# Product-key retrieval of a two-layer decoder: half units, pair sums on TensorE, one batch of exp and one of Silu per token tile

## The chip, the core and the metric

The kernel runs on one core of a Trainium2 chip. Its engines are TensorE (PE, with its weight loads shown apart as PEld), VectorE (DVE), ScalarE (ACT), GpSimd (POOL) and SyncE (SP, which issues DMAs). The metric is the device time of one execution in microseconds, as the median of several runs.

## What is computed

The kernel is a whole decoder of two layers on 1024 tokens of width 256. The change lies in one stage, the retrieval feed-forward of layer 0. Cut to it, the reference is:

```python
h = einsum('btc,pc->btp', silu(x @ W_up.T + b_up), W_down) + b_down     # 128 wide
q = (h @ W_q.T) as [2 sides, tokens, 8 heads, 64]
sim = einsum('pbthn,hkpn->pbthk', q, keys)            # 45 similarities per side and head
scores, idx = top_k(sim, 8)                            # per side
all_scores = scores[0][..., :, None] + scores[1][..., None, :]
sc, pk = top_k(all_scores, 8)                          # 8 best of 64 pairs
indices = ix * 45 + iy of those
z = einsum('btd,bthkd->bthk', h, down_embed[indices])
z = silu(z * softmax(sc))
out = einsum('bthk,bthkd->btd', z, up_embed[indices])
x = x + out
```

## The kernel before

No row of a table is gathered. `weigh_experts` works on all 45 x 45 = 2025 experts (PAIRS) in dense form and masks all but the chosen 8. The 1024 tokens are 8 tiles (NT) of 128; a tile has 8 heads, and one head of one tile is a unit (64 units of 128 x 2025 fp32). `r.hT` is the state h transposed, `r.to_sims` maps it to the 2 x 360 similarities, `r.down` and `r.up` are the two embedding tables. `private_state`, the function before, makes `r.hT`.

For each unit four engines work one after the other, tied by semaphores. GpSimd adds the two sides' similarities into one of five buffers of pair sums (L631; two of the five are the memory of `xT` and `ctxT`). ScalarE takes exp of the sum less the head's maximum into a slot of the ring `w` (L703, 10 slots). VectorE keeps those whose pair sum reaches the eighth best of the head (`mask`, L766) and multiplies by the softmax's scale and by `z`, the projection on all 2025 rows of `down` that lies in PSUM (`weigh`, L775). ScalarE takes Silu (L711). TensorE turns the unit in 16 blocks of 128 tokens x 128 experts and adds the 8 heads up in PSUM as it does so (`head_sum`, L677). After 8 heads ScalarE copies the sum to `wT` (L729, L731), and TensorE multiplies by `up` (`output`, L653). Once per tile TensorE also makes `z` (`projections`, L645), VectorE finds the best keys (`choose`, L743 to L755), and adds the result to x (`residual`, L781). The similarities of all tiles (L664) are made at the stage's start.

The order on each engine is the order of the code. VectorE runs mask(u), weigh(u-1). ScalarE works in batches of 4 units: 4 Silus, 4 exps, and so on. `z` fills 4 of the 8 PSUM banks and `head_sum` the other 4. The stages before and after are apart from this one: each is a block that all engines leave together.

Of the kernel before, what the change touches and what calls it, by code (L numbers as in the profile page):

```python
# [15 lines left out]
P = 128  # L16
# [457 lines left out]
BATCH = 4  # L474
# [115 lines left out]
def weigh_experts(nc, sh, r):  # L590
# [4 lines left out]
    with ExitStack() as ctx:  # L595
        sb, ps, sem = scope(nc, ctx, "r2_")
        RING = 10
        sims = sb("sims", [P, NT, 2 * SIDE])
        pair_sum = sb("pair_sum", [P, 3, PAIRS])

        sums = [pair_sum[:, k, :] for k in range(3)] + [a[:, :, :].rearrange("p c n -> p (c n)")[:, 0:PAIRS] for a in (sh.xT, sh.ctxT)]
        SUMS = len(sums)
        w = sb("w", [P, RING, PAIRS])
# [3 lines left out]
        kept = sb("kept", [P, 2, HEADS_R, TOP])  # L607
        neg_max = sb("neg_max", [P, 2, HEADS_R])
        below_max = sb("below_max", [P, HEADS_R, TOP])
        kept_exp = sb("kept_exp", [P, HEADS_R, TOP])  # L610
        scale = sb("scale", [P, 2, HEADS_R])
        head_sum = ps("head_sum", [P, 4, HALF])
        z = ps("z", [P, 4, HALF])
        sims_ready, sims_copied, z_ready = sem("sims_ready"), sem("sims_copied"), sem("z_ready")
        best_ready, kept_ready, scale_ready = sem("best_ready"), sem("kept_ready"), sem("scale_ready")
        summed_pairs, exp_done, masked, weighted, silu_done, summed = (
            sem("summed_pairs"), sem("exp_done"), sem("masked"), sem("weighted"), sem("silu_done"), sem("summed"))
        wT_copied, out_ready, out_added = sem("wT_copied"), sem("out_ready"), sem("out_added")
        block = ctx.enter_context(nc.Block())

        @block.gpsimd
        def _(pool):
            for u in range(UNITS):
                t, h = divmod(u, HEADS_R)
                if h == 0:
                    pool.wait_ge(sims_copied, t + 1)
                if u >= SUMS:
                    pool.wait_ge(masked, u - SUMS + 1)
                a = sims[:, t, h * KEYS:(h + 1) * KEYS].rearrange("p (a o) -> p a o", o=1)
                b = sims[:, t, SIDE + h * KEYS:SIDE + (h + 1) * KEYS].rearrange("p (o b) -> p o b", o=1)  # L630
                nc.gpsimd.tensor_tensor(sums[u % SUMS].rearrange("p (a b) -> p a b", b=KEYS),  # L631
                                        a.broadcast_to([P, KEYS, KEYS]), b.broadcast_to([P, KEYS, KEYS]),
                                        ALU.add).then_inc(summed_pairs, 1)
            norm_pool(nc, pool, sh.ln, sh.ln.norms + 1)
# [1294 lines left out]
```

## Time and profile before

| | before |
|---|---|
| median of 3 runs | 1270.38 us (1269.29 to 1270.54) |
| profiled execution: its own time, and the span of its trace | 1268.92 us, 1267.1 us |
| busy over the span: PE, DVE, ACT, POOL | 978.5, 852.1, 598.8, 466.5 us |
| retrieval stage, from the first similarity product (208.76 us) to the last residual (661.67 us) | 453 us |

In the page's slices one digit is the busy share of a fortieth of the span (31.7 us) in tenths. In a group's row stand the line, the engine, the operation, the tensors, the count, the busy time, the mean of one in ns, and the idle time before them with what ended it. TensorE runs a product in fp32 as two instructions, so 1024 blocks of L677 are 2048 MATMULs, and such a MATMUL is called a pass here. A MATMUL's own duration contains the part that overlaps its neighbour; its pace is read from many in a row.

### The profile page before, as it was taken

The numbers are of one execution on the slowest core, as the hardware profiler recorded it, in microseconds if no ns is written. First come the engines' busy times: TensorE is split into PE (matmuls) and PEld (weight loads), VectorE is DVE, ScalarE is ACT, GpSimd is POOL, SyncE is SP. The second block draws the span as 40 slices with busy tenths as digits, with TensorE's granted clock in tenths as the row PEclk, the third lists the DMA queues.
The fourth block names the chain that finished last, engine by engine and source line by source line (L and its number), as shares of the span: only waits on it lengthen the run. The fifth ranks groups of instructions, "written<-read, shape, count | busy, mean of one in ns | idle before, by whom it ended". The sixth has DMA issues, their size and how long they took to land. (4 is left out here: it accounts for less than half of the span.)

```text
span 1267.1 us, 14674 instructions
## 1 busy us (share of the span) xinstructions
PE 978.5 (77%) x5537; PEld 647.1 (51%) x5537; DVE 852.1 (67%) x1192; ACT 598.8 (47%) x693; POOL 466.5 (37%) x278
## 2 busy tenths in 40 slices
PE   5669897349878889798989666877888888676990
PEld 2334743138777778687873255442222232355770
DVE  4663303999999999999702566687888788342442
ACT  2113032675866876777600233258777767311220
POOL 1133003855555555555000022205555555231004
PEclk9769989569898899898998979795555555568995
DMA  3020020000000000000002000946877876214113
GB/s 116 1 67 1 5 100 1 0 1 1 1 1 1 1 1 1 1 1 1 1 1 88 1 1 1 333 107 121 154 150 150 142 159 135 58 46 156 64 51 116
DMA packets 155448, 73.95 MB, mean 58 GB/s; under 512 B 138813, under 2 KB 151297, under 8 KB 154178
## 3 DMA queue, kind: packets, MB, share of 16 engines
q1 hardware_dynamic: 153842, 68.81, 21.5%
q0 software_dynamic: 1536, 4.20, 1.1%
q8 instruction: 45, 0.74, 0.2%
q14 instruction: 25, 0.20, 0.1%
HBM read 27.90 MB, written 11.53 MB: 31 GB/s over the span
## 5 line engine op out<-in xcount | busy, mean ns | idle before, releaser
L677 PE MATMUL r_head_sum<-ident,r_w 128*128 128x128 f32 (+1 forms) x2048 | 243.3, 283 | 41.7 <-DVE x L781 22.5
L677 PEld LDWEIGHTS r_head_sum<-ident,r_w 128*128 128x128 f32 (+1 forms) x2048 | 241.7, 199 | 48.4 <-issue 48.2
L631 POOL TENSOR_TENSOR r_pair_sum<-r_sims 128x2025 f32<-128x2025 f32 x39 | 142.1, 3646 | 148.8 <-DVE r_w L766 93.4
L1357 POOL CAST c_rounded<-c_probs 128x1024 bf16<-128x1024 int16 x128 | 133.2, 1040 | 156.2 <-ACT c_probs L1416 156.2
L1416 ACT ACTIVATE c_probs<-c_scores,c_bias,c_q_scale 128x1024 int16<-128x1024 f32 x128 | 154.2, 1205 | 61.3 <-DVE c_bias L1429 52.4
L1427 DVE TENSOR_REDUCE c_neg_max<-c_scores 128x1 f32<-128x1024 f32 x128 | 155.5, 1215 | 17.0 <-PE c_scores L1368 16.7
L775 DVE SCALAR_TENSOR_TENSOR r_w<-r_w,r_scale,r_z 128x2025 f32<-128x2025 f32 x64 | 148.0, 2314 | 7.9 <-PE r_z L645 7.0
L1368 PE MATMUL c_scores<-c_kT,c_qT 64*128 64x512 bf16 x256 | 129.9, 612 | 17.8 <-ACT c_probs L1416 14.3
L766 DVE SCALAR_TENSOR_TENSOR r_w<-r_pair_sum,r_kept,r_w 128x2025 f32<-128x2025 f32 x39 | 130.6, 3350 | 2.3 <-ACT r_w L703 2.2
L711 ACT ACTIVATE r_w<-r_w 128x2025 f32<-128x2025 f32 x64 | 116.1, 1882 | 4.2 <-DVE r_w L775 4.1
L1378 PEld LDWEIGHTS c_mixed<-c_v,c_pT 128*128 128x128 bf16 x1024 | 37.1, 106 | 124.8 <-issue 118.7
L703 ACT ACTIVATE r_w<-r_pair_sum,r_neg_max 128x2025 f32<-128x2025 f32 x39 | 76.8, 1981 | 34.4 <-PE r_head_sum L677 24.0
L653 PE MATMUL r_head_sum<-r_up,r_wT 128*128 128x256 f32 (+1 forms) x256 | 62.5, 406 | 16.1 <-ACT r_wT L731 16.1
L118 POOL TENSOR_TENSOR ln_rstd<-ln_rstd,ln_minus_half 128x8 f32<-128x8 f32 x6 | 9.9, 1646 | 163.8 <-DVE ln_rstd L104 155.5
L1378 PE MATMUL c_mixed<-c_v,c_pT 128*128 128x16 bf16 x1024 | 48.0, 177 | 23.4 <-DVE c_o L1438 17.4
L653 PEld LDWEIGHTS r_head_sum<-r_up,r_wT 128*128 128x128 f32 (+1 forms) x256 | 51.5, 204 | 25.5 <-ACT r_wT L731 17.8
L645 PE MATMUL r_z<-r_down,r_hT 128*128 128x512 f32 (+1 forms) x64 | 36.9, 729 | 32.5 <-DVE r_w L775 32.5
L631 POOL TENSOR_TENSOR xT<-r_sims 128x2025 f32<-128x2025 f32 x13 | 49.2, 3781 | 30.4 <-DVE r_w L766 30.4
L1791 DVE TENSOR_TENSOR e_gated<-e_hidden,e_gated 128x176 f32<-128x176 f32 x40 | 13.7, 342 | 65.7 <-ACT e_gated L1785 65.7
L631 POOL TENSOR_TENSOR ctxT<-r_sims 128x2025 f32<-128x2025 f32 x12 | 45.5, 3792 | 27.6 <-DVE r_w L766 27.6
L1686 POOL DMA_INDIRECT e_row<-expert_rows,e_place x16 | 15.3, 958 | 100.3 <-DMA expert_rows<-e_made 95.7
L1736 PE MATMUL e_hidden<-ew_w,e_rowT 128*128 x128 | 43.2, 460 | 0.0
(275 smaller groups left out, 1559.8 us busy)
## 6 DMA issues: line engine op xcount, KB each, us to landing
ew_w<-in_w SPq DMA_DIRECT2D x2, 2992.0 KB, 14.2
sorted_rows<-ew_w SPq DMA_DIRECT2D x1, 4096.0 KB, 40.2
e_row<-sorted_rows SPq DMA_DIRECT2D x8, 512.0 KB, 8.3
expert_rows<-e_made SPq DMA_DIRECT2D x8, 512.0 KB, 2.9
ew_w<-in_w_near SPq DMA_DIRECT2D x1, 2176.0 KB, 24.1
ctxT<-in_ctxT SPq DMA_DIRECT2D x2, 1024.0 KB, 8.8
r_up<-in_up SPq DMA_DIRECT2D x1, 2048.0 KB, 10.1
c_pT<-c_rounded SPq DMA_TRANSPOSE x128, 2.8
```

What stands on the lines that cost most here:

```text
L631: nc.gpsimd.tensor_tensor(sums[u % SUMS].rearrange("p (a b) -> p a b", b=KEYS), a.broadcast_to([P, KEYS, KEYS]), b.broadcast_to([P, KEYS, ...
L653: last = nc.tensor.matmul(head_sum[:, 0, 0:D], wT[0:k, b, :], r.up[0:k, b, :], start=(b == 0), stop=(b == PB - 1))
L677: last = nc.tensor.matmul(head_sum[0:m, b // 4, (b % 4) * P:(b % 4 + 1) * P], w[:, u % RING, b * P:b * P + m], ident[:, :], start=(h == 0 ...
L703: nc.scalar.activation(w[:, u % RING, :], sums[u % SUMS], ACT.Exp, bias=neg_max[:, t % 2, h:h + 1]).then_inc(exp_done, 1)
L711: nc.scalar.activation(w[:, u % RING, :], w[:, u % RING, :], ACT.Silu).then_inc(silu_done, 1)
L766: nc.vector.scalar_tensor_tensor(w[:, u % RING, :], sums[u % SUMS], kept[:, t % 2, h, TOP - 1:TOP], w[:, u % RING, :], ALU.is_ge, ALU.mult ...
L775: nc.vector.scalar_tensor_tensor(w[:, u % RING, :], w[:, u % RING, :], scale[:, t % 2, h:h + 1], z[:, :, :].rearrange("p a b -> p (a b)")[ ...
L1357: nc.gpsimd.tensor_copy(rounded[:, u % ROUNDED, :], probs[:, u % RING, :]).then_inc(rounded_ready, 1)
L1368: last = nc.tensor.matmul(scores[:, u % SCORED, n, :], s.qT[at, h // 2, t * P:(t + 1) * P], s.kT[at, h // 2, n * HALF:(n + 1) * HALF], sta ...
L1378: last = nc.tensor.matmul(mixed[:, 0, h * HD_C:(h + 1) * HD_C], pT[:, u % TURNED, n, :], s.v[:, n, h * HD_C:(h + 1) * HD_C], start=(n == 0 ...
L1416: nc.scalar.activation(probs[:, u % RING, :], scores[:, u % SCORED, :, :].rearrange("p a b -> p (a b)"), ACT.Exp, bias=bias[:, t, h:h + 1] ...
L1427: chain.step(nc.vector.tensor_reduce(neg_max[:, t, h:h + 1], scores[:, u % SCORED, :, :].rearrange("p a b -> p (a b)"), AX.X, ALU.max, neg ...
```

## The change

The unit is cut in two: a left half of 1024 experts and a right half of 1001. A tile has 16 steps (STEPS): the 8 heads' left halves, then the 8 right ones. Per step:

- TensorE makes the pair sums in PSUM (`add_pairs`): the product of the head's 90 turned similarities (`simsT`) and a table `pick` of zeros and ones, 90 x 2025, that GpSimd writes at the stage's start. Two PSUM buffers of two banks (`pair`) hold them. To get `simsT`, TensorE turns the similarities (`turn_similar`) and VectorE copies them.
- ScalarE takes exp from PSUM into `w`, now 24 slots of 1024.
- VectorE compares the exponential with that of the eighth best (`least`) and multiplies by `z` in one instruction (`mask`), into one of 4 buffers of 1024 that lie in `xT` and `ctxT`.
- GpSimd multiplies this with the exponential.
- ScalarE takes Silu, with the softmax's scale as the scale of the activation.
- TensorE turns 8 blocks (`turn`), as before.

`z` and `head_sum` are made per half and take two banks each. VectorE, no longer ScalarE, copies `head_sum` to `wT` and the similarities out of PSUM.

The core of the diff:

```diff
-        RING = 10
...
+        RING = 24
+        ZM = 4
...
+        scratch = [a[:, c, :] for a in (sh.xT, sh.ctxT) for c in range(2)]
...
+            for u in range(NT * STEPS):
+                t, half, h, n = step(u)
+                pool.wait_ge(masked, u + 1)
+                nc.gpsimd.tensor_tensor(w[:, u % RING, 0:n], w[:, u % RING, 0:n], scratch[u % ZM][:, 0:n],
+                                        ALU.mult).then_inc(weighted, 1)
...
+            def similar(t):
+                if t >= 1:
+                    pe.wait_ge(exp_done, STEPS * t - 1)
...
+            def turn_similar(t):
+                pe.wait_ge(sims_copied, t + 1)
+                if t >= 1:
+                    pe.wait_ge(exp_done, STEPS * t)
...
+            def project(t, half):
+                if t + half >= 1:
+                    pe.wait_ge(masked, STEPS * t + HEADS_R * half)
...
+            def add_pairs(u):
+                t, half, h, n = step(u)
+                k = u % STEPS
+                if k < 2:
+                    pe.wait_ge(simsT_copied, t + 1)
+                else:
+                    pe.wait_ge(exp_done, u - 1)
+                lo = halves[half][0]
+                for j in range(2):
+                    m = min(HALF, n - j * HALF)
+                    last = nc.tensor.matmul(pair[:, k % 2, j, 0:m], simsT[:, h, :],
+                                            pick[:, lo + j * HALF:lo + j * HALF + m], start=True, stop=True)
+                last.then_inc(paired, 1)
+
+            def turn(u):
+                t, half, h, n = step(u)
+                pe.wait_ge(silu_done, u + 1)
...
+                if h == 0 and half == 1:
+                    pe.wait_ge(wT_copied, 2 * t + 1)
...
+                first = STEPS * t
+                for k in range(2, STEPS):
+                    add_pairs(first + k)
+                    if k == 4 and t >= 1:
+                        output(t - 1)
+                    if k == HEADS_R + 2:
+                        project(t, 1)
+                for k in range(STEPS):
+                    if t + 1 < NT:
+                        if k == 0:
+                            similar(t + 1)
+                        if k == 2:
+                            turn_similar(t + 1)
+                        if k == 4:
+                            project(t + 1, 0)
+                        if k == 7:
+                            add_pairs(first + STEPS)
+                            add_pairs(first + STEPS + 1)
+                    turn(first + k)
+            output(NT - 1)
...
             for t in range(NT):
...
+                exps(t)
+                silus(t)
...
-                nc.vector.scalar_tensor_tensor(w[:, u % RING, :], sums[u % SUMS], kept[:, t % 2, h, TOP - 1:TOP],
-                                               w[:, u % RING, :], ALU.is_ge, ALU.mult).then_inc(masked, 1)
...
+                if u >= ZM:
+                    dve.wait_ge(weighted, u - ZM + 1)
+                nc.vector.scalar_tensor_tensor(scratch[u % ZM][:, 0:n], w[:, u % RING, 0:n], least[:, t % 2, h:h + 1],
+                                               flat(z[:, :, :])[:, 0:n], ALU.is_ge, ALU.mult).then_inc(masked, 1)
...
+            for t in range(NT):
+                scales(t)
+                for k in range(STEPS):
+                    mask(STEPS * t + k)
+                    if t >= 1:
+                        if k == 1:
+                            copy_sum(t - 1, 1)
+                        if k == 6:
+                            residual(t - 1)
+                if t + 1 < NT:
+                    copy_similar(t + 1)
+                    choose(t + 1)
+                copy_sum(t, 0)
```

TensorE, kernel before, from the last block of one tile (`r_head_sum<-ident,r_w` is a turned block, `<-r_up,r_wT` the output product, `r_z` the projection):

```order
L677 MATMUL r_head_sum<-ident,r_w 105x128
L653 MATMUL r_head_sum<-r_up,r_wT 128x256 x16
L677 MATMUL r_head_sum<-ident,r_w 128x128 x15
L677 MATMUL r_head_sum<-ident,r_w 105x128
L677 MATMUL r_head_sum<-ident,r_w 128x128 x15
L677 MATMUL r_head_sum<-ident,r_w 105x128
L645 MATMUL r_z<-r_down,r_hT 128x512 x3
L645 MATMUL r_z<-r_down,r_hT 128x489
L677 MATMUL r_head_sum<-ident,r_w 128x128 x15
```

TensorE, changed kernel, the same place (`r_pair<-r_pick,r_simsT` is a pair sum):

```order
L717 MATMUL r_head_sum<-ident,r_w 105x128
L704 MATMUL r_pair<-r_pick,r_simsT 128x512 x6
L726 MATMUL r_head_sum<-r_up,r_wT 128x256 x16
L704 MATMUL r_pair<-r_pick,r_simsT 128x512 x7
L704 MATMUL r_pair<-r_pick,r_simsT 128x489
L704 MATMUL r_pair<-r_pick,r_simsT 128x512
L704 MATMUL r_pair<-r_pick,r_simsT 128x489
L704 MATMUL r_pair<-r_pick,r_simsT 128x512
L704 MATMUL r_pair<-r_pick,r_simsT 128x489
L690 MATMUL r_z<-r_down,r_hT 128x512
L690 MATMUL r_z<-r_down,r_hT 128x489
```

Between the turned blocks of two tiles there stand now 14 steps of pair sums, two products each, with the output product among them. The turned blocks come after them in one stretch, whose first part is (changed kernel, TensorE, from the last pair sum of a tile; `r_pair<-ident,r_sims` are the turned similarities):

```order
L704 MATMUL r_pair<-r_pick,r_simsT 128x489
L671 MATMUL r_pair<-r_to_sims,r_hT 128x360 x2
L717 MATMUL r_head_sum<-ident,r_w 128x128 x16
L680 MATMUL r_pair<-ident,r_sims 90x128 x8
L717 MATMUL r_head_sum<-ident,r_w 128x128 x16
L690 MATMUL r_z<-r_down,r_hT 128x512 x2
L717 MATMUL r_head_sum<-ident,r_w 128x128 x24
L704 MATMUL r_pair<-r_pick,r_simsT 128x512 x4
L717 MATMUL r_head_sum<-ident,r_w 128x128 x15
```

ScalarE, kernel before, over one tile (`r_w<-r_pair_sum`, `<-xT`, `<-ctxT` are exps, `r_w<-r_w` Silus):

```order
L703 ACTIVATE r_w<-xT,r_neg_max 128x2025
L703 ACTIVATE r_w<-ctxT,r_neg_max 128x2025
L703 ACTIVATE r_w<-r_pair_sum,r_neg_max 128x2025 x2
L711 ACT_TABLE_LOAD
L711 ACTIVATE r_w<-r_w 128x2025 x4
L703 ACT_TABLE_LOAD
L703 ACTIVATE r_w<-r_pair_sum,r_neg_max 128x2025
L703 ACTIVATE r_w<-xT,r_neg_max 128x2025
L703 ACTIVATE r_w<-ctxT,r_neg_max 128x2025
L703 ACTIVATE r_w<-r_pair_sum,r_neg_max 128x2025
L729 COPY r_wT<-r_head_sum 128x1920
L731 COPY r_wT<-r_head_sum 105x128
```

ScalarE, changed kernel, over one tile:

```order
L762 ACT_TABLE_LOAD
L762 ACTIVATE r_kept_exp<-r_below_max 128x64
L768 ACTIVATE r_w<-r_pair,r_neg_max 128x1024 x8
L768 ACTIVATE r_w<-r_pair,r_neg_max 128x1001 x8
L776 ACT_TABLE_LOAD
L776 ACTIVATE r_w<-r_w,r_scale 128x1024 x8
L776 ACTIVATE r_w<-r_w,r_scale 128x1001 x8
```

No Silu of a tile stands ahead of its last exp now, and two tables are loaded per tile instead of four.

## Rows read from the trace of the kernel before

**Rows 1.** The page's slices, tenths of busy time and of TensorE's clock.

```profile
DVE  4663303999999999999702566687888788342442
...
PEclk9769989569898899898998979795555555568995
```

**Rows 2.** Busy time of each engine (instructions), clock and DMA in two windows.

```profile
308.00:612.20 304.20, 256.20 (x1776) 231.12 (x1776) 297.28 (x263) 224.40 (x138) 169.24 (x47) 0.93 0.00 1
208.70:661.70 453.00, 355.76 (x2400) 315.04 (x2400) 402.02 (x381) 302.36 (x190) 236.60 (x64) 0.89 0.00 1
```

**Rows 3.** Instructions of L766, L631, L775: shortest/median/longest in ns.

```profile
L766 DVE SCALAR_TENSOR_TENSOR r_w<-r_pair_sum,r_kept,r_w x39: 2314/3643/5706, 221.1 to 612.3; 128x2025 f32<-128x2025 f32 x39
...
L631 POOL TENSOR_TENSOR r_pair_sum<-r_sims x39: 3592/3640/4045, 211.1 to 589.1; 128x2025 f32<-128x2025 f32 x39
...
L775 DVE SCALAR_TENSOR_TENSOR r_w<-r_w,r_scale,r_z x64: 2309/2312/2325, 230.7 to 626.9; 128x2025 f32<-128x2025 f32 x64
```

**Rows 4.** Timeline, one unit's worth: start, duration, engine, instruction.

```profile
350.81 2.31 DVE L775 SCALAR_TENSOR_TENSOR r_w<-r_w,r_scale,r_z 128x2025 f32<-128x2025 f32 x1
353.05 3.76 DVE L766 SCALAR_TENSOR_TENSOR r_w<-r_pair_sum,r_kept,r_w 128x2025 f32<-128x2025 f32 x1
...
351.04 3.65 POOL L631 TENSOR_TENSOR ctxT<-r_sims 128x2025 f32<-128x2025 f32 x1 [2.27 <-DVE r_w L766]
```

**Rows 5.** Timeline of ScalarE: the copies that end the first and seventh tile.

```profile
308.00 1.76 ACT L729 COPY r_wT<-r_head_sum 128x1920 f32<-128x1920 f32 x1 [5.09 <-PE r_head_sum L677]
...
612.22 1.76 ACT L729 COPY r_wT<-r_head_sum 128x1920 f32<-128x1920 f32 x1 [5.09 <-PE r_head_sum L677]
```

**Rows 6.** Timeline of TensorE: unbroken stretches of each product.

```profile
208.76 2.66 PE L664 MATMUL r_head_sum<-r_to_sims,r_hT 128*128 128x360 f32 x8 [1.11 <-PEq L512]
...
309.98 7.18 PE L653 MATMUL r_head_sum<-r_up,r_wT 128*128 128x256 f32 x32 [2.02 <-ACT r_wT L731]
...
332.45 3.66 PE L645 MATMUL r_z<-r_down,r_hT 128*128 128x512 f32 x8 [1.63 <-DVE r_w L775]
...
621.98 28.78 PE L677 MATMUL r_head_sum<-ident,r_w 128*128 128x128 f32 x256 [0.60 <-DVE x L781]
...
652.77 8.86 PE L653 MATMUL r_head_sum<-r_up,r_wT 128*128 128x256 f32 x32 [2.02 <-ACT r_wT L731]
```

**Rows 7.** Timeline of weight loads, first and last of 24 with one distance.

```profile
195.04 0.19 PEld L564 LDWEIGHTS r_low<-r_wide,p_w_down 128*128 128x128 f32 x1 [0.24 <-issue]
...
204.92 0.19 PEld L564 LDWEIGHTS r_low<-r_wide,p_w_down 128*128 128x128 f32 x1 [0.24 <-issue]
```

**Rows 8.** A product over 16 rows and 512 columns, and its window's clock.

```profile
59.46 7.19 PE L268 MATMUL a_proj<-a_inverseT,a_spread 16*128 16x512 f32 x8
...
59.40:70.00 10.60, 10.60 (x17) 5.28 (x17) 3.61 (x6) 0.57 (x1) 0.00 (x0) 0.50 0.00 0
```

**Rows 9.** Groups of L653 between 308.0 and 612.2 us.

```profile
L653 PE MATMUL r_head_sum<-r_up,r_wT 128*128 128x256 f32 x192 | 46.4, 404 | 12.1 <-ACT r_wT L731 12.1
```

**Rows 10.** Groups of ScalarE over the whole span.

```profile
L703 ACT ACTIVATE r_w<-r_pair_sum,r_neg_max 128x2025 f32<-128x2025 f32 x39 | 76.8, 1981 | 34.4 <-PE r_head_sum L677 24.0 <-POOL r_pair_sum L631 10.3
L1416 ACT ACTIVATE c_probs<-c_scores,c_bias,c_q_scale 128x1024 int16<-128x1024 f32 x128 | 154.2, 1205 | 61.3 <-DVE c_bias L1429 52.4
L711 ACT ACTIVATE r_w<-r_w 128x2025 f32<-128x2025 f32 x64 | 116.1, 1882 | 4.2 <-DVE r_w L775 4.1
L711 ACT ACT_TABLE_LOAD x15 | 19.2, 1283 | 0.3
```

**Rows 11.** Single lines of VectorE and GpSimd: count, shortest/median/longest in ns.

```profile
L582 DVE COPY r_to_sims<-r_low x1: 907/907/907, 189.4 to 189.4; 128x720 f32<-128x720 f32 x1
...
L401 POOL TENSOR_TENSOR m_own<-xT,m_mask x8: 2339/2367/3315, 85.6 to 103.6; 128x1024 f32<-128x1024 f32 x8
...
L220 POOL MEMSET a_gain<- x1: 1801/1801/1801, 12.2 to 12.2; 128x2048 f32 x1
...
L227 POOL TENSOR_SCALAR_AFFINE_SELECT a_spread<-a_spread x1: 500/500/500, 14.9 to 14.9; 16x256 f32<-16x256 f32 x1
```

More of the change, by code:

```diff
@@ L473 @@
 UNITS = NT * HEADS_R
-BATCH = 4
+ROUNDING = 2.0 ** -21
 def retrieval_tables(nc, ctx, sh):
@@ L596, in weigh_experts @@
         sb, ps, sem = scope(nc, ctx, "r2_")
-        RING = 10
[L598 to L603, printed above, removed]
+        RING = 24
+        ZM = 4
+        HEAD_ROWS = 2 * KEYS
+        LEFT = 2 * HALF
+        STEPS = 2 * HEADS_R
+        halves = [(0, LEFT), (LEFT, PAIRS - LEFT)]
+        blocks = [LEFT // P, PB - LEFT // P]
+        pick = sb("pick", [HEAD_ROWS, PAIRS])
+        sims = sb("sims", [P, 2 * SIDE])
+        simsT = sb("simsT", [HEAD_ROWS, HEADS_R, P])
+        scratch = [a[:, c, :] for a in (sh.xT, sh.ctxT) for c in range(2)]
+        w = sb("w", [P, RING, LEFT])
         wT = sb("wT", [P, PB, P])
@@ new lines, in turn @@
+            def turn(u):
+                t, half, h, n = step(u)
+                pe.wait_ge(silu_done, u + 1)
+                if h == 0 and half == 0 and t >= 1:
+                    pe.wait_ge(out_added, t)
+                if h == 0 and half == 1:
+                    pe.wait_ge(wT_copied, 2 * t + 1)
+                for b in range(blocks[half]):
+                    m = min(P, n - b * P)
+                    last = nc.tensor.matmul(head_sum[0:m, b // 4, (b % 4) * P:(b % 4 + 1) * P],
+                                            w[:, u % RING, b * P:b * P + m], ident[:, :],
+                                            start=(h == 0 and b % 4 == 0), stop=(h == HEADS_R - 1), skip_group_check=True)
+                last.then_inc(summed, 1)
@@ L667, in _ @@
[L667 to L682 removed]
+            similar(0)
@@ L697, in exps @@
-            def exps(g):
-                for u in range(BATCH * g, BATCH * (g + 1)):
-                    t, h = divmod(u, HEADS_R)
-                    act.wait_ge(summed_pairs, u + 1)
+                for u in range(STEPS * t, STEPS * (t + 1)):
+                    _, half, h, n = step(u)
+                    act.wait_ge(paired, u + 1)
                     if u >= RING:
                         act.wait_ge(summed, u - RING + 1)
-                    nc.scalar.activation(w[:, u % RING, :], sums[u % SUMS], ACT.Exp,
+                    nc.scalar.activation(w[:, u % RING, 0:n], flat(pair[:, u % 2, :, :])[:, 0:n], ACT.Exp,
@@ L704, in exps, with silus @@
                                          bias=neg_max[:, t % 2, h:h + 1]).then_inc(exp_done, 1)
[L705 to L709 removed]
+            def silus(t):
+                act.wait_ge(scale_ready, t + 1)
+                for u in range(STEPS * t, STEPS * (t + 1)):
+                    _, half, h, n = step(u)
                     act.wait_ge(weighted, u + 1)
[L711 removed]
```

193 lines of the change are left out of this document (86 added, 107 removed).

## The prediction

> **What bounds the kernel now.** I read the page's slices first. From slice 8 to slice 19 the VectorE digit is 9 [rows 1]: this is the retrieval stage. The windows say it in microseconds: from 308.0 to 612.2 us VectorE is busy for 297.3 of 304.2 us, TensorE for 256.2, ScalarE for 224.4, GpSimd for 169.2 [rows 2]. So VectorE sets the pace, and TensorE is not far behind.
>
> The instructions of VectorE's two lines show why it is so busy. The product with `z` (L775), whose second operand lies in PSUM, takes 2.31 us in all 64 cases; the mask (L766), whose two operands both lie in SBUF, takes 2.31 us at best but 3.64 in the median [rows 3]. The timeline has the reason: GpSimd's addition starts at 351.04 and ends at 354.69, the mask starts at 353.05 and ends at 356.81, which is 2.1 us after GpSimd's end [rows 4]. The mask stands still while GpSimd works, and the next addition waits for the mask's buffer. The product with `z` ran from 350.81 beside the same addition and lost nothing.
>
> How long a tile takes comes from the copies that end the first and the seventh tile: (612.22 - 308.00) / 6 = 50.7 us [rows 5]. The whole stage takes 453 us.
>
> **What TensorE does per tile, before and after.** This is where the change is decided, so I price each of its products from unbroken stretches, at the full clock (2.4 GHz, granted 1.00).
>
> - A pass over 512 columns: 24 weight loads lie at one distance, (204.92 - 195.04) / 23 = 0.43 us [rows 7].
> - Turned blocks: 256 passes in 28.78 us are 0.1124 us each [rows 6]. A tile has 128 blocks, 256 passes: 28.8 us, before and after, for half units have as many blocks.
> - Output product: 7.2 us for 32 passes [rows 6].
> - Projection `z`: 8 passes, 3.66 us with the tail of the last, so 3.5 [rows 6].
> - Similarities: 8 passes in 2.66 us for two tiles, 1.3 per tile [rows 6].
>
> That makes 40.8 us per tile before, beside 50.7. The change adds two items:
>
> - Turned similarities: 8 blocks, 16 passes at 0.1124: 1.8 us.
> - Pair sums: a left half is 2 products of 512 columns, 4 passes, 4 x 0.43 = 1.72 us; a right one has 1001 columns, 1.68. Per tile 8 x 1.72 + 8 x 1.68 = 27.2 us.
>
> Sum: 40.8 + 1.8 + 27.2 = 69.8 us per tile. This is more than the 50.7 us that a tile takes now, before any wait is counted. Nothing hides it: TensorE runs its queue in order.
>
> Two things about that price. The pair sums contract over 90 rows, not 128. The nearest row with few rows contracts over 16: 8 passes of 512 columns in 7.19 us, 0.88 with the tail, at a granted clock of 0.50 (1.2 GHz) [rows 8]. That is twice the 0.43 of 128 rows at the full clock, so the number of rows buys nothing. The other is a page that prices a pass lower. The row gives 0.43 us per MATMUL instruction of 512 columns in fp32, and two of these for a product. The Trainium skill, "TensorE: Matmul & The Clock Gate", section "Back-to-back issue gap", gives columns / 2.4 GHz + 2.5 ns, 0.216 us for 512 columns. By that rule a left half would cost 0.86 us and the pair sums 13.7 us per tile, 13.5 less; over 8 tiles the estimate would be 108 us lower. The row of this kernel, in fp32 like the pair sums, decides.
>
> **Waits on TensorE that the new order adds.** Let 0 be the start of `add_pairs(2)` of a tile. Pair sums 2 to 4 end at 5.2 us, the output product at 12.4, pair sums 5 to 10 at 22.5, the right projection at 24.2, pair sums 11 to 15 at 32.6.
>
> - *Pair sums behind exps.* `add_pairs(u)` waits for exp u - 2. An exp of 2025 columns takes 1.98 us, hence about 1.1 for 1024; the nearest row of 1024 columns that reads PSUM has 1.205 [rows 10]. Two steps of TensorE are 3.4 us; the way round a buffer is 1.7 (sum) + 0.15 (tail) + 1.1 to 1.2 + about 0.1 for the two hand-overs, 3.2 at most. No wait, but a thin margin. I take nothing.
> - *First turn behind the last exp.* ScalarE now has all 16 Silus behind all 16 exps. The last exp ends at 32.6 + 1.2, then a table load of 1.28 [rows 10], then a Silu of half of 1.88 and a fixed part, 1.03, and a hand-over: 36.2. TensorE covers 1.3 of this with the next tile's similarities and idles 2.3 us.
> - *First right turn behind the copy of the left sum.* VectorE copies 1024 columns out of PSUM; its row is 0.91 us for 720 [rows 11], so 1.3, with hand-overs 1.4. TensorE's next instruction is `turn(8)`, which waits: 1.4 us.
> - *Clock.* After a wait of 2.02 us the output product took 7.18 us once and 8.86 another time [rows 6]; six of them sum to 46.4, 0.55 more each than 7.18 [rows 9]. Two such waits per tile: 1.0 us. Bounds: 0 and 2 x 1.7.
>
> Period: 69.8 + 2.3 + 1.4 + 1.0 = 74.5 us.
>
> **Do the others keep up?** GpSimd's product of two full operands of 1024 columns takes 2.34 us (median 2.37, longest 3.32) [rows 11]: 16 steps are 37 us, 53 at the longest. Following the masks (sums ready at the times above; masks 8 and later wait for the right projection at 24.2), GpSimd starts step 8 at 25.5 and ends step 15 at 44. The Silus start at 35, one per 0.97 us, so Silu 11 runs at 46 and never waits. TensorE's turn 8 is due only at 59. Even at 5 us per step GpSimd would be on time for the turns that need it. The masks read one operand from SBUF and `z` from PSUM, like L775, which GpSimd did not slow [rows 3]: half of 2.31, 1.2 us, 19 per tile; with `choose`, copies and residual VectorE has about 30. ScalarE has 16 x 1.1 + 16 x 1.0 + 2 x 1.28 + 0.3 = 36. The stall of the mask is gone, VectorE falls from 50 busy to 30, and all of that becomes idle time. The next tile's `choose` runs at 36 to 45 us and is needed at 52. The two pair sums that are made early (k == 7) let two exps and masks run ahead; the 24 slots of `w` are never short, since pair sums 2 and later stand behind all turns.
>
> **Ends of the stage.** Start: GpSimd must write `pick` before the first sum. A memset of 2048 columns takes 1.8 us; the affine select has only small rows, 0.5 us for 256 columns [rows 11], which by its slope I put at 3.4 for 2025 (between 2 and 4). So `pick` is there 9 us after the stage's start, step 2 starts after 12.4. Meanwhile similarities, turning and `choose` run, about 10. End: the last tile has no next one, its turns end at 36.2 + 28.8 + 1.4 = 66.4, the copies at 68.0, the output product at 76.9 (8.86, as before).
>
> Stage: 12.4 + 7 x 74.5 - 7.2 (the first tile has no output product in it) + 76.9 = 603.6 us, against 453. Difference +150.6. Against the profiled execution's 1268.9 us this is 1419.5. The median of the runs is 1.5 above that execution: 1421 us. The stages behind come later by the same amount and keep their length, since all engines leave a block together; only `pick` and the buffers are new, and no load crosses the stage.
>
> **Rivals.**
>
> - *A. TensorE-bound as summed, 80%.* 1395 to 1447 us: with no clock loss (7 x 1.0 less) and half the waits at the low end, with 3.4 instead of 1.0 for the clock at the high end.
> - *B. TensorE-bound and worse, 10%.* Either the way round the `pair` buffers does not fit (each 0.1 us over 1.7 costs 14 x 8 x 0.1 = 11 us; at 1.95 per step +28), or the clock stays at the 0.93 of today [rows 2] instead of near 1: 7% of 70 x 8 is 39 us, of which 8 are counted. Time 1449 to 1455, with both 1480. For it: the margin of 0.2 us. Against it: TensorE idles less than today.
> - *C. Lighter than summed, 5%.* No wait and no clock loss: 69.8 per tile, 1388 us. Or the passes of the pair sums at half the price of their row: 1421 - 128 x 0.85 = 1312 us; no row speaks for that. It is what the section of the Trainium skill named above would give, and I give it 1 of the 5.
> - *D. Faster than before, 3%.* A pair sum is cheap, as if a product with a table of zeros and ones were not two full passes. With p us per half step the stage is 603.6 - 128 x (1.7 - p); it equals 453 at p = 0.52, and at 0.43, a quarter of the price, it is 441, a time of 1259 us. Then the lost stall of VectorE would show as a gain. Against it: all fp32 products of the trace run in two passes, each at its columns' price [rows 6 to 8].
> - *E. No difference, 2%.* The same with p near 0.5.
>
> **How the numbers follow.** The predicted time is A's. The range goes from C's upper part to B's first: 1390 to 1455, which leaves out some of C, B's joint case, D and E, about 1.5 in 10. What a measurement can tell from no change is 0.2%, 2.5 us. Slower: A, B, C, 95%; faster 3%; same 2%.
>
> **What the profile would show.** Slices of the stage with TensorE at 9 throughout and VectorE at 4; MATMULs of the pair sums at a pace of 0.43 us, 14 steps in 24 us plus output and projection; masks at 1.2 us without a second length; GpSimd near 2.3 us; distance of the `wT` copies of one half in successive tiles 74 to 75 us; TensorE idle 2.3 us before the first turn and 1.4 before the ninth. The prediction is wrong if the pair sums pace at another price, if a wait on `exp_done` stands before each, or if TensorE waits in the turns for Silus that wait for GpSimd.

## The result: 10.8% slower, and the profile after

| | before | after |
|---|---|---|
| median, runs of one chip | 1270.46 us (1269.29 to 1271.25, 4 runs) | 1407.34 us (1406.70 to 1408.68, 4 runs) |
| ratio, 95% interval | | 1.1080 (1.1060 to 1.1099) |
| profiled execution, span | 1268.92 us, 1267.1 us | 1407.79 us, 1406.0 us |
| retrieval stage | 208.76 to 661.67: 453 us | 207.97 to 801.39: 593.4 us |
| behind it, to the end of the span | 605.4 us | 604.6 us |

The prediction said 1421 us, in 1390 to 1455, and slower at 95%. All of the difference lies in the retrieval stage. Behind the stage the traces of the experiments have 604.4 to 606.3 us too, but for three (`sums_f32r_no_waits`, `turns_f32r_only`, `turns_f32r_residual`: 616.0 to 617.3), whose profiled execution is the slowest of its kernel. The page of the changed kernel (slices of 35.2 us):

```profile
PE 1178.9 (84%) x6113; PEld 738.2 (53%) x6113; DVE 699.5 (50%) x1264; ACT 593.1 (42%) x783; POOL 533.0 (38%) x345
...
PE   6669899998989898999998796668688888757991
...
DVE  4673217443443524353524225748788887732442
...
PEclk9679899999999999999999988879655555558996
```

TensorE stands at 8 and 9 from slice 7 to slice 22, VectorE at 2 to 5 from slice 8 on, where it stood at 9 before [rows 1]. A window of 509 us, about seven tiles long, inside the stage (busy us and instructions of PE, PEld, DVE, ACT, POOL, then the clock), and the similarities of two tiles, from whose starts the length of a tile is read:

```profile
280.00:789.00 509.00, 480.55 (x2584) 352.76 (x2584) 205.24 (x361) 255.95 (x241) 254.70 (x110) 0.98 0.00 1
```

```profile
243.63 1.38 PE L671 MATMUL r_pair<-r_to_sims,r_hT 128*128 128x360 f32 x4
...
681.94 1.38 PE L671 MATMUL r_pair<-r_to_sims,r_hT 128*128 128x360 f32 x4
```

A tile takes (681.94 - 243.63) / 6 = 73.05 us, against 50.7 before [rows 5]. TensorE is busy for 94% of the window, VectorE for 40%. The timeline of TensorE over one tile shows each item and each wait (start, duration, instruction, in brackets the wait before it):

```profile
390.29 1.38 PE L671 MATMUL r_pair<-r_to_sims,r_hT 128*128 128x360 f32 x4
394.10 3.84 PE L717 MATMUL r_head_sum<-ident,r_w 128*128 128x128 f32 x32 [2.44 <-ACT r_w L776]
397.77 1.04 PE L680 MATMUL r_pair<-ident,r_sims 128*90 128x128 f32 x8
398.65 3.74 PE L717 MATMUL r_head_sum<-ident,r_w 128*128 128x128 f32 x32
402.22 1.88 PE L690 MATMUL r_z<-r_down,r_hT 128*128 128x512 f32 x4
403.94 5.52 PE L717 MATMUL r_head_sum<-ident,r_w 128*128 128x128 f32 x48
409.30 3.60 PE L704 MATMUL r_pair<-r_pick,r_simsT 90*128 90x512 f32 x8
412.73 1.95 PE L717 MATMUL r_head_sum<-ident,r_w 128*128 128x128 f32 x16
416.14 14.49 PE L717 MATMUL r_head_sum<-ident,r_w 128*128 128x128 f32 x128 [1.46 <-DVE r_wT L840]
430.47 5.32 PE L704 MATMUL r_pair<-r_pick,r_simsT 90*128 90x512 f32 x12
435.62 7.07 PE L726 MATMUL r_head_sum<-r_up,r_wT 128*128 128x256 f32 x32
442.53 10.35 PE L704 MATMUL r_pair<-r_pick,r_simsT 90*128 90x512 f32 x24
452.72 1.84 PE L690 MATMUL r_z<-r_down,r_hT 128*128 128x512 f32 x4
454.40 8.56 PE L704 MATMUL r_pair<-r_pick,r_simsT 90*128 90x512 f32 x20
462.79 1.38 PE L671 MATMUL r_pair<-r_to_sims,r_hT 128*128 128x360 f32 x4
```

Both predicted waits are there, 2.44 before the first turn and 1.46 before the ninth. The pair sums stand in four pieces, 3.60 + 5.32 + 10.35 + 8.56 = 27.8 us. An instruction's end overlaps the start of the next by 0.17 us (409.30 + 3.60 against 412.73), here called its tail; without four tails it is 27.2 us. No wait interrupts them. The distance of this tile is 72.50; in two of the six it is 74.1, because there the 32 instructions behind the first wait take 5.46 us instead of 3.84. The windows over such a stretch and over that of the tile above show the granted clock (0.68 and 1.00, the third figure from the end):

```profile
319.96:325.27 5.31, 5.30 (x33) 5.31 (x34) 2.46 (x17) 5.31 (x6) 5.31 (x4) 0.68 0.01 3
...
394.10:397.77 3.67, 3.67 (x32) 3.67 (x33) 2.43 (x17) 3.67 (x4) 3.67 (x3) 1.00 0.02 4
```

The lines of the other engines (shortest, median, longest in ns):

```profile
L832 DVE SCALAR_TENSOR_TENSOR xT<-r_w,r_least,r_z x64: 1249/1264/1281, 218.1 to 754.0; 128x1024 f32<-128x1024 f32 x32, 128x1001 f32<-128x1001 f32 x32
...
L659 POOL TENSOR_TENSOR r_w<-r_w,xT x64: 2304/2340/2368, 219.5 to 760.5; 128x1024 f32<-128x1024 f32 x32, 128x1001 f32<-128x1001 f32 x32
...
L768 ACT ACTIVATE r_w<-r_pair,r_neg_max x128: 1097/1098/1115, 216.8 to 756.3; 128x1024 f32<-128x1024 f32 x64, 128x1001 f32<-128x1001 f32 x64
...
L776 ACT ACTIVATE r_w<-r_w,r_scale x128: 1113/1124/1149, 246.2 to 774.2; 128x1024 f32<-128x1024 f32 x64, 128x1001 f32<-128x1001 f32 x64
```

The mask has one length now, 1.26 us, although GpSimd works beside it: the stall of [rows 3, 4] is gone. The Trainium skill, "SBUF — State Buffer", section "Who interferes with whom", says that a VectorE instruction with two SBUF operands contends with a GpSimd instruction that reads SBUF, and one with a single SBUF operand, outside the modes that use two ports, does not; the mask's second operand is `z` in PSUM, and by that rule, the trace agrees. A line of `choose` with two SBUF operands fits the other half: `r_grid` (L809) takes 0.68 us at best and 1.98 in the median.

### The profile page after: what moved, and what is told of

The parts are those of the page before. It is cut to its first block and busy times, and to the rows that moved or that the text cites. A ratio compares the mean times of both kernels' runs of the same rounds, so it can differ in the third digit from the quotient of the medians.

```text
span 1406.0 us, 16222 instructions
## 1 busy us (share of the span) xinstructions
PE 1178.9 (84%) x6113; PEld 738.2 (53%) x6113; DVE 699.5 (50%) x1264; ACT 593.1 (42%) x783; POOL 533.0 (38%) x345
## 5 line engine op out<-in xcount | busy, mean ns | idle before, releaser
L768 ACT ACTIVATE r_w<-r_pair,r_neg_max 128x1001 f32<-128x1001 f32 (+1 forms) x128 | 141.5, 1106 | 262.7 <-PE r_pair L704 262.7
L704 PE MATMUL r_pair<-r_pick,r_simsT 90*128 90x512 f32 (+1 forms) x512 | 222.3, 587 | 1.5 <-POOL r_pick L651 1.5
L659 POOL TENSOR_TENSOR r_w<-r_w,xT 128x1024 f32<-128x1024 f32 (+1 forms) x64 | 148.5, 2338 | 169.9 <-DVE xT L832 169.9
L659 POOL TENSOR_TENSOR r_w<-r_w,ctxT 128x1024 f32<-128x1024 f32 (+1 forms) x64 | 149.6, 2361 | 86.8 <-DVE ctxT L832 86.8
L1500 DVE TENSOR_REDUCE c_neg_max<-c_scores 128x1 f32<-128x1024 f32 x128 | 155.5, 1215 | 17.0 <-PE c_scores L1441 16.8
L704 PEld LDWEIGHTS r_pair<-r_pick,r_simsT 90*128 90x128 f32 x512 | 95.7, 189 | 112.9 <-issue 83.4
L776 ACT ACTIVATE r_w<-r_w,r_scale 128x1001 f32<-128x1001 f32 (+1 forms) x128 | 132.7, 1125 | 0.1
L832 DVE SCALAR_TENSOR_TENSOR xT<-r_w,r_least,r_z 128x1024 f32<-128x1024 f32 (+1 forms) x64 | 79.8, 1266 | 90.0 <-ACT r_w L768 57.6
L832 DVE SCALAR_TENSOR_TENSOR ctxT<-r_w,r_least,r_z 128x1024 f32<-128x1024 f32 (+1 forms) x64 | 80.5, 1268 | 34.3 <-ACT r_w L768 19.9
L843 DVE COPY r_wT<-r_head_sum 128x896 f32<-128x896 f32 x8 | 8.7, 1091 | 96.8 <-PE r_head_sum L717 96.8
L840 DVE COPY r_wT<-r_head_sum 128x1024 f32<-128x1024 f32 x8 | 9.8, 1224 | 94.2 <-PE r_head_sum L717 94.2
```

What stands on the lines that cost most here:

```text
L659: nc.gpsimd.tensor_tensor(w[:, u % RING, 0:n], w[:, u % RING, 0:n], scratch[u % ZM][:, 0:n], ALU.mult).then_inc(weighted, 1)
L704: last = nc.tensor.matmul(pair[:, k % 2, j, 0:m], simsT[:, h, :], pick[:, lo + j * HALF:lo + j * HALF + m], start=True, stop=True)
L768: nc.scalar.activation(w[:, u % RING, 0:n], flat(pair[:, u % 2, :, :])[:, 0:n], ACT.Exp, bias=neg_max[:, t % 2, h:h + 1]).then_inc(exp_don ...
L776: nc.scalar.activation(w[:, u % RING, 0:n], w[:, u % RING, 0:n], ACT.Silu, scale=scale[:, t % 2, h:h + 1]).then_inc(silu_done, 1)
L832: nc.vector.scalar_tensor_tensor(scratch[u % ZM][:, 0:n], w[:, u % RING, 0:n], least[:, t % 2, h:h + 1], flat(z[:, :, :])[:, 0:n], ALU.is_ ...
L1500: chain.step(nc.vector.tensor_reduce(neg_max[:, t, h:h + 1], scores[:, u % SCORED, :, :].rearrange("p a b -> p (a b)"), AX.X, ALU.max, neg ...
```

## The experiments

The theory was the prediction's: TensorE bounds the stage, by the price of the pair sums, 1.70 us a half step, and by two waits that the order makes. The rivals were that the order of the buffers (`exp_done`) or a slower clock costs what I put on the price; that the gain on VectorE was never worth much; and that GpSimd's product is a second bound just behind. Ratios and medians are against the kernel before on the same chip (1269.4 to 1270.9 us).

### The price by itself

Every pair sum is made twice, into the same place.

```diff
-                for j in range(2):
+                for _ in range(2):
+                    for j in range(2):
...
```

> The changed kernel with every pair sum made twice (the second overwrites the first with the same values). Theory (TensorE's pair sums are fully on the path): 27.2 us more per tile, 1407 + 8 x 27.2 = 1625, between 1610 and 1632. Rival (part of the sums is hidden behind other engines): less than 1600.

1625.01 us in one run, so the rival (under 1600) falls. (1625.0 - 1407.3) / 128 = 1.70 us per half step, which is the row's price. The stretches say it again: the 14 steps that took 24.2 us of TensorE (5.32 + 10.35 + 8.56) take 10.46 + 20.53 + 16.95 = 47.9.

```profile
414.40 10.46 PE L705 MATMUL r_pair<-r_pick,r_simsT 90*128 90x512 f32 x24
...
431.62 20.53 PE L705 MATMUL r_pair<-r_pick,r_simsT 90*128 90x512 f32 x48
...
453.67 16.95 PE L705 MATMUL r_pair<-r_pick,r_simsT 90*128 90x512 f32 x40
```

### The two waits

`adds_later` makes the next tile's two early pair sums one turn later, ahead of turn 8 and so inside the wait for the copy of the left sum. `no_waits` does that too, and moves the output product behind the last pair sum, so that it covers the table load and the first Silu; the residual then stands behind VectorE's 16 masks.

```diff
-                        if k == 7:
+                        if k == 8:
                             add_pairs(first + STEPS)
```

```diff
-                    if k == 4 and t >= 1:
-                        output(t - 1)
...
+                if t >= 1:
+                    output(t - 1)
                 for k in range(STEPS):
...
-                        if k == 6:
-                            residual(t - 1)
+                if t >= 1:
+                    residual(t - 1)
```

> The changed kernel with only the two early pair sums moved between the eighth and the ninth turn. Theory: the wait of 1.46 us for the copy of the left sum is covered in 7 tiles, and the one before the first turn stays at 2.44: 1407 - 10 = 1397, between 1394 and 1400. Rival (the wait only moves to another place): 1404 or above.

1393.41 us in one run, 13.9 less, as expected; the rival (1404 or above) falls. A tile takes 71.58 us (first tile's similarities at 242.43, seventh's at 671.88), 1.47 less, which is the wait of 1.46. The wait of 2.44 stays, and so do slow stretches behind it in three tiles (5.25 to 5.47 us).

> The changed kernel with two pieces of TensorE's order moved: the output product of the tile before stands behind the last pair sum (it then covers the wait of the first turn), with the residual moved behind the tile's last mask, and the next tile's two early pair sums stand between the eighth and ninth turn (they cover the copy of the left sum). Theory (TensorE's own work sets the pace, and its only idle time is these two waits of 2.44 and 1.46 us): 3.9 us less in each of 7 tiles, 2 to 3.6 in the last, and the slow clock after the wait (1.6 us in 3 of 7 tiles) gone: 1407 - 27 - 3 - 5 = 1370 to 1378 us, TensorE busy over 98% of the stage. Rival (the chain mask, GpSimd, Silu paces the tile and would show in these places again): no more than 10 us less, 1397 or above, with TensorE waiting for Silus elsewhere.

1369.27 us (1367.1 to 1371.3), ratio 1.0774 (1.0755 to 1.0793); the rival (1397 or above) falls. In the timeline of this kernel two starts of a tile:

```profile
382.70 1.37 PE L671 MATMUL r_pair<-r_to_sims,r_hT 128*128 128x360 f32 x4
...
450.81 1.37 PE L671 MATMUL r_pair<-r_to_sims,r_hT 128*128 128x360 f32 x4
```

```profile
280.00:600.00 320.00, 320.00 (x1701) 230.82 (x1701) 146.97 (x278) 182.36 (x172) 179.42 (x78) 1.00 0.00 1
```

The tile takes 68.11 us and TensorE never idles: this is the bare sum of its work. The two waits and their clock were worth 38 us of the 137; the other 99 are TensorE's work and what is left at the two ends of the stage, and no order of the same instructions takes that work away.

### What VectorE's stall was worth

The kernel before, with GpSimd making only its first five sums. The other 59 exps read stale sums, and ScalarE multiplies every exponent by 1/64 so that it stays finite: the retrieval's output is no longer the reference's. ScalarE no longer waits for sums either.

```diff
-            for u in range(UNITS):
+            for u in range(SUMS):
...
-                if u >= SUMS:
-                    pool.wait_ge(masked, u - SUMS + 1)
```

> The kernel before, with only the first five pair sums made by GpSimd; all later units reuse these five buffers (so the result is not the retrieval's: units 5 to 63 take exp and mask of the pair sums of the first five, and the exponent is scaled by 1/64 to stay finite). All instructions of the other engines stay. It shows what the removal of GpSimd's interference alone is worth where TensorE gets no new work. Theory (the mask's 3.64 us are 2.31 plus a stall behind GpSimd, and VectorE sets the pace): masks all at 2.31, VectorE about 39 us per tile instead of 49.5, then TensorE with its 40.8 us of work and its waits paces at 45 to 47: 1225 to 1245 us. Rival (the tile of 50.7 us was already bound by TensorE and its waits): 1262 or above. Rival (the mask is slow for another reason than GpSimd): masks stay at 3.64 and the time at 1270.

1217.9 us in one run, 52.1 below the kernel before on the same chip and a little below the expected 1225. Both rivals fall. The mask's median drops from 3.64 to 2.32 us, and the copies that end the first and the fourth tile give a tile of (427.35 - 294.26) / 3 = 44.4 us, against 50.7:

```profile
L764 DVE SCALAR_TENSOR_TENSOR r_w<-r_pair_sum,r_kept,r_w x39: 2314/2322/5705, 220.5 to 559.2; 128x2025 f32<-128x2025 f32 x39
```

```profile
294.26 1.76 ACT L727 COPY r_wT<-r_head_sum 128x1920 f32<-128x1920 f32 x1 [5.09 <-PE r_head_sum L675]
...
427.35 1.76 ACT L727 COPY r_wT<-r_head_sum 128x1920 f32<-128x1920 f32 x1 [5.09 <-PE r_head_sum L675]
```

The same rule of the Trainium skill fits the shorter masks. The run takes away GpSimd's interference and its additions together and does not part the two. Taking the additions from GpSimd was thus worth some 6.3 us per tile in the old form, with TensorE busy for 287.9 of 320 us; the change pays 27.2 us of TensorE per tile for it.

### The product on VectorE instead of GpSimd

GpSimd's loop of products goes out, and VectorE makes each product behind the next mask.

```diff
+            def product(u):
+                t, half, h, n = step(u)
+                dve.wait_ge(masked, u + 1)
+                nc.vector.tensor_tensor(w[:, u % RING, 0:n], w[:, u % RING, 0:n], scratch[u % ZM][:, 0:n],
+                                        ALU.mult).then_inc(weighted, 1)
...
                     mask(STEPS * t + k)
+                    if k >= 1:
+                        product(STEPS * t + k - 1)
```

> The changed kernel with GpSimd's product given to VectorE (behind each next mask); GpSimd only writes the table at the start. Theory (TensorE sets the pace, GpSimd and VectorE are covered): VectorE goes from 30 to about 49 us busy per tile of 72.5, the time stays at 1403 to 1412 us. Rival (GpSimd's 37 us of product, one after the other behind the masks, pace the tile): a product of 1.2 us instead of 2.34 saves up to 18 us per tile, below 1350 us.

1447.36 us in one run: 40 slower than the change, where I had expected no difference. The rival (GpSimd's products set the pace, below 1350) falls. VectorE has room (190.95 of 320 us busy), and each product takes 1.2 us instead of GpSimd's 2.34. What failed is a place in the order, in this kernel's timelines of VectorE and TensorE:

```profile
414.07 0.90 DVE L784 COPY r_sims<-r_pair 128x720 f32<-128x720 f32 x1
...
415.03 1.94 PE L675 MATMUL r_pair<-ident,r_sims 128*90 128x128 f32 x8 [2.86 <-DVE r_sims L784]
416.76 4.27 PE L712 MATMUL r_head_sum<-ident,r_w 128*128 128x128 f32 x32
```

The similarities were ready at 404.3, but their copy stands behind all masks and products of the tile. The copy ends at 415.0, TensorE waits 2.86 us for it, and the pieces behind run slower (1.94 and 4.27 us instead of 1.04 and 3.74). That is 4.3 us of the 5.5 that a tile loses (78.56 against 73.05). Most of the rest is the stretch behind the first wait, which takes 5.46 us in all seven tiles here and in three of them in the change. GpSimd's share in the change thus matters, not by its pace, but because it keeps VectorE early for one copy.

### Pair sums in float32r

The similarities are cut into a rounded part and its remainder, both in float32r, and a pair sum is two accumulated products of one instruction each, in place of one fp32 product of two. The table of zeros and ones is exact in either type. VectorE writes one more operand per tile.

```diff
-        simsT = sb("simsT", [HEAD_ROWS, HEADS_R, P])
+        simsT = [sb("simsT%d" % part, [HEAD_ROWS, HEADS_R, P], F32R) for part in range(2)]
...
+                    for part in range(2):
+                        last = nc.tensor.matmul(pair[:, k % 2, j, 0:m], simsT[part][:, h, :],
+                                                pick[:, lo + j * HALF:lo + j * HALF + m], start=(part == 0), stop=(part == 1))
```

> The changed kernel with the pair sums made in the reduced float32 type of TensorE: the turned similarities are split in a high and a low part of 12 significant bits each, so that a product is two one-pass MATMULs of float32r instead of the two MATMULs of fp32, accumulated in PSUM. VectorE makes the second part with one more instruction per tile (1.2 us). Theory (the price of the pair sums is the whole slowdown, and it is a price per pass): if a float32r MATMUL of 512 columns takes about 0.22 us, a half step costs 0.86 us instead of 1.70 and the exps (1.10 us each) become the pace of that phase: 14 x 0.6 + 2 x 0.85 = 10 us less per tile, 1320 to 1330 us. If it takes 0.43 us like an fp32 MATMUL, nothing changes: 1405 to 1412. Rival (GpSimd or ScalarE paces the tile as a whole): 1400 or above although the passes are shorter.

1347.24 us (1346.39 to 1349.41), ratio 1.0612 (1.0593 to 1.0631). 60 us gained, some 20 less than expected; the rival (1400 or above) falls. TensorE's timeline:

```profile
421.28 2.19 PE L710 MATMUL r_pair<-r_pick,r_simsT 90*128 90x512 f32 x8
423.76 2.18 PE L710 MATMUL r_pair<-r_pick,r_simsT 90*128 90x512 f32 x8 [0.29 <-ACT r_w L774]
426.17 2.16 PE L710 MATMUL r_pair<-r_pick,r_simsT 90*128 90x512 f32 x8 [0.23 <-ACT r_w L774]
```

Two steps are 2.19 us of work but come every 2.4: a step costs 1.20 us, not 1.0, because now the way round the two `pair` buffers over an exp of 1.11 us does set the pace. The prediction's own sum for that way, with 1.0 for a pair sum instead of 1.7, gives 2.35 to 2.45 us for two steps. The other part of the shortfall is the clock: the first 32 instructions behind the first wait take 5.46 us in all seven tiles that have a next one, where the change had that in three.

> The pair sums as two one-pass float32r MATMULs together with the moved order of the run without TensorE's two waits. In the run with float32r sums alone a half step's sums took about 1.2 us (paced by the exps of 1.10), and the time was 1347; the moved order alone took 4.4 us off each tile. Theory (TensorE and, among the pair sums, ScalarE's exps set the pace, the two gains add): 1347 - 8 x 4.4 = 1312, and since the output product no longer lets the exps catch up among the sums, some of it less: 1308 to 1322 us. Rival (with TensorE lighter, the chain mask, GpSimd 2.34 us each, Silu sets the pace): 1335 or above, TensorE waiting for Silus in the turns.

With the order of `no_waits` as well: 1329.0 us (1328.55 to 1344.03), ratio 1.0464 (1.0445 to 1.0483), above the 1322 expected and below the rival's 1335. A wait replaced those taken away:

```profile
434.53 5.19 PE L723 MATMUL r_head_sum<-ident,r_w 128*128 128x128 f32 x32 [2.60 <-DVE x L857]
```

The first turn needs the PSUM of the output product, and VectorE adds that to x only behind its 16 masks, and pair sums at 1.2 us come faster than GpSimd's products at 2.34: the last masks wait 1.0 us each for GpSimd to free a scratch buffer, so that the residual begins at 433.97, 3.2 us behind the end of the output product.

### Turned blocks in float32r

ScalarE writes each Silu as float32r into a ring `g` of 8, and a turned block is one MATMUL instead of two. The ring `w` has 16 slots, and an exp waits for the Silu that frees its slot, no longer for the turned blocks. The order is that of `no_waits`. The Silus are rounded, so the output differs slightly.

```diff
-                                            w[:, u % RING, b * P:b * P + m], ident[:, :],
+                                            g[:, u % GR, b * P:b * P + m], identr[:, :],
...
-                    nc.scalar.activation(w[:, u % RING, 0:n], w[:, u % RING, 0:n], ACT.Silu,
+                    nc.scalar.activation(g[:, u % GR, 0:n], w[:, u % RING, 0:n], ACT.Silu,
```

> The changed kernel in the order of no_waits (1369.3 us), with the turned blocks in float32r (ScalarE writes the Silus in that type, one MATMUL per block of 0.11 us instead of two) but the pair sums in fp32 as in the change. The kernel rounds the Silus to float32r, so its result differs slightly. Theory, TensorE is the bound: of its 68.1 us per tile 128 x 0.1125 = 14.4 us go, 53.7 are left, 1369 - 115 = 1254 us; with a late residual and slow clock as in the kernel that has both in float32r, 3 to 6 us per tile more, 1275 to 1300 us. Rival: once the turns are short the pair sums do not matter, because GpSimd (37.5 us per tile and idle while VectorE chooses) or the way over the Silus sets the tile; then it comes within 5 us of 1251.4.

This kernel keeps the pair sums in fp32. 1265.0 us (1262.63 to 1275.06), ratio 0.9962 (0.9948 to 0.9976), 0.4% below the kernel before. Its windows and two tile starts:

```profile
280.00:600.00 320.00, 320.00 (x1461) 211.86 (x1460) 180.03 (x341) 220.85 (x209) 219.22 (x96) 1.00 0.00 1
```

```profile
355.65 1.37 PE L678 MATMUL r_pair<-r_to_sims,r_hT 128*128 128x360 f32 x4
...
409.31 1.37 PE L678 MATMUL r_pair<-r_to_sims,r_hT 128*128 128x360 f32 x4
```

53.66 us per tile, all of it TensorE at full clock; the sum said 53.7. The time is 11 above 1254, between the theory's two figures, since the first and the last tile gain less (58.1 us between the first two starts; the stage is 106.5 us shorter than in `no_waits`, where eight tiles at 14.4 would be 115). Between the tiles no wait for the residual shows; that a pair sum every 1.7 us gives GpSimd the time is my reading of it. The rival, within 5 us of 1251.4, falls.

> As the run before, and in addition the Silus write rounded float32r values (11 mantissa bits kept) into a ring of 8 of their own, and TensorE turns the blocks in one float32r MATMUL each instead of two fp32 ones; the ring w has 16 slots. The retrieval's weights are thus rounded to 11 mantissa bits. Theory (TensorE's passes are what the tile costs): a block costs between 0.11 and 0.19 us instead of 0.225 (a float32r pass of 128 columns against its weight load), 5 to 14 us less per tile, unless the Silus (1.04 us each) become the pace of that phase, which caps the gain at 16 x 0.76 = 12: 1215 to 1280 us, so below or near the kernel before. Rival (GpSimd's chain or the order of exps and Silus in batches paces before that): above 1290.

Both in float32r: 1251.39 us (1250.27 to 1251.94), ratio 0.9849 (0.9831 to 0.9867), inside the expected 1215 to 1280. 64 turned blocks take 7.11 us, 0.111 each. But some 10 us less of pair sums per tile (17.5 in its timeline, against 27.7 in `no_waits`) bought only 13.6 us in all: TensorE idles 2.60 us for the residual and then runs slowly (window 280 to 600: busy 295.36 of 320, clock 0.93).

```profile
399.90 3.65 PE L729 MATMUL r_head_sum<-r_identr,r_g 128*128 128x128 f32 x16 [2.60 <-DVE x L868]
...
414.71 7.11 PE L729 MATMUL r_head_sum<-r_identr,r_g 128*128 128x128 f32 x64
```

The last run moves that residual from behind mask 15 to behind mask 13.

```diff
+                        if k == 13:
+                            residual(t - 1)
...
-                if t >= 1:
-                    residual(t - 1)
```

> The kernel with pair sums and turns in float32r (1251.4 us), with one instruction group of VectorE moved: the residual of the tile before stands behind mask 13 of the tile and no longer behind mask 15. In that kernel's trace masks 12 to 15 wait 1.01 us each for GpSimd, so that the residual ends 3 us after the output product; the first turn waits 2.60 us for it, and the pieces of TensorE behind that wait run at the slow clock: 3.65 + 1.91 + 2.77 + 4.08 = 12.4 us where full speed would be about 1.8 + 1.04 + 1.8 + 3.6 = 8.2. Theory: TensorE's order is the bound and the late residual costs 2.6 us of wait and up to 4.2 us of clock per tile. Without both the tile falls from 50.5 to 44 to 46 us: 7 times 4.5 to 6.5 us is 32 to 45 us, so 1206 to 1220 us. Rival: the Silus are the bound, since Silu 15 needs GpSimd's sixteenth product (16 x 2.34 us from the first mask on, which stands behind choose and the first exp); then turns only wait elsewhere, and the time stays within 5 us of 1251.

1232.11 us in the median of three runs (1225.17 to 1236.9; the profiled one, at 1243.7, is not in the median or the ratio), ratio 0.9699 (0.9656 to 0.9742). It is the fastest kernel of this study, 3% faster than before, but 19 us were gained where at least 32 were expected; the stage by itself is 18.4 us shorter in the two traces (417.6 against 436.0). The late residual was a cost, and the rival (no effect) falls. In the timeline of its profiled run stands what is left:

```profile
398.04 1.75 PE L690 MATMUL r_pair<-ident,r_sims 128*90 128x128 f32 x8 [1.39 <-DVE r_sims L806]
399.44 3.66 PE L729 MATMUL r_head_sum<-r_identr,r_g 128*128 128x128 f32 x16
```

The copy of the similarities is now late by 1.39 us, and the slow stretch is still there in some tiles (a later one does the same 16 turns in 1.98 us). The tiles behind the first are 46.7 to 50.8 us long, where 44 to 46 were expected.

## Why the prediction was right, step by step

- *TensorE becomes the bound; nothing hides the pair sums.* Shown: `double_sums` adds its full 217.7 us, and in `no_waits` TensorE is busy for 320 of 320 us and the kernel is still 99 us slower than before.
- *The pair sum's price, 1.72 and 1.68 us.* Measured 1.70 in the difference of `double_sums`. The pace in the trace is 0.43 us per MATMUL. The Trainium skill's rule ("TensorE: Matmul & The Clock Gate", "Back-to-back issue gap", 0.216 us for 512 columns), the lower price in rival C, does not give the pace of an fp32 MATMUL here: the sum by it would have been 1421 - 108 = 1313 us, 94 below the measured time. Rivals D and E fall by the same run.
- *69.8 us of TensorE per tile.* Measured 68.1, in `no_waits`. The term that was too large by 0.9 is the turned similarities: 8 instructions in 1.04 us, where I had put 16 passes (1.8). They are made by the transpose instruction, which shows one MATMUL per block here. The remaining 0.8 is tails and rounding in the other terms: turns 28.55 for 28.8, output 6.92 for 7.2, `z` 3.4 for 3.5, similarities 1.2 for 1.3. The pair sums are 27.16 for 27.2.
- *Waits, 2.3 and 1.4 us.* 2.44 and 1.46. `adds_later` and `no_waits` show that the first is the batch of Silus behind the exps, and the second the copy of the left sum: each goes when its cover is there.
- *Clock, 1.0 us per tile.* 0.7 in the seven tiles: a stretch that costs 1.62 us behind the first wait in three of them (two of the six distances), at a granted clock of 0.68. The second wait of 1.46 us was never followed by one, though the prediction priced both waits alike; the size came out near, the place did not.
- *No wait on `exp_done`, with a margin of 0.2 us.* Right at fp32, where no wait stands between pair sums. `sums_f32r` has 2.4 us for the way round with a pair sum of 1.0, so 1.4 beside the sum; with the fp32 sum of 1.7 that makes 3.1, and the margin to two steps was 0.3.
- *The others keep up.* VectorE works 205.24 / 509 x 73.05 = 29.5 us per tile (30), ScalarE 36.7 (36), GpSimd 36.6 (37). GpSimd ended the sixteenth product 44.1 us after the start of step 2 (44). The mask was 1.26 (1.2), the product 2.34 (2.34), the exp 1.10 (1.1), the Silus 1.04 apart (0.97).
- *The start.* Step 2 began 10.2 us after the stage, not 12.4: the two affine selects took 2.31 us each, where I had 3.4 from the slope of one small row; the bounds of 2 and 4 held it.
- *The end.* 77.6 us from the last tile's third pair sum to the residual (76.9). Here luck helped: the 128 instructions behind the wait of 3.65 us took 17.02 us at a clock of 0.85, 2.5 more than the next 128 (14.49), which the prediction did not have, and the output product took 7.18 instead of 8.86, 1.7 less.
- *The bounds of rival A.* Its conditions give less than it states: 1421 - 7 for the clock - 13 for half the waits is 1401, not 1395, and 1421 + 7 x 2.4 is 1438, not 1447. Rival B's clock alone gives 1452, not 1455. The measured time lies inside either way.

The 13.7 us between 1421 and 1407.3 are: 8.7 in the seven tile periods (the turned similarities, the clock, the tails), 2.2 in the start, less 0.8 in the end, 0.8 each from an earlier start of the stage and a shorter rest, and 1.95 because the profiled execution lies 0.45 us above the median and not 1.5 below it.

What the prediction did not ask is what TensorE's products cost in another type: with the waits covered and both products in float32r the same division of the work comes out 3% faster than the kernel before. That kernel rounds the Silus, which the kernel before does not; without that rounding the best is `sums_f32r_no_waits`, 4.6% slower. The old division with its turned blocks in float32r was not run, so how much of the 3% the new division gives is open.

## What to carry to other kernels

Before work moves from an engine at 98% to another, write down what the other already does per period: 40.8 of 50.7 us were used here, and 27 more did not fit, however much the first engine gained. Price a product by the MATMUL instructions that it becomes and by a row of the same type in the same trace; the table of zeros and ones cost the same here as data. When two orders are possible, put a product that nothing waits for (here the output product) in front of the instruction that must wait, and look at each short copy that stands behind a long queue of another engine's work.

## What was not expected of the hardware

- A product in float32r was one MATMUL at about 0.24 us per 512 columns (8 in 2.10 us with the tail of 0.17), and 0.111 us for a turned block of 128 x 128 with its weight load, against 0.225 in fp32.
- After a wait of TensorE of 2.44 us the next 32 instructions of turned blocks took 3.84 us in some tiles and 5.46 in others of the same kernel, with the same work around them. The granted clock was 0.68 in one of the slow stretches and 1.00 in a fast one. What decides between the two was not settled.
- With two waits close together (2.44 and 2.86 us in `product_vector`) the pieces between and behind them ran slowly (5.47, 1.94 and 4.27 us for 3.84, 1.04 and 3.74); in the float32r kernels one of 1.39 us was enough in some tiles.
